# Three attention stages of one tower: weight loads at other places of the DMA queue, GpSimd's split in other halves, other orders of VectorE's last steps, and an order of its own for the last stage

### What does this kernel compute?

```python
h = tok(x)                       # embedding, 1 layer: attention, MLP with relu, post-norms
h = h + vit(layernorm(h))        # 8 layers: attention and MLP with gelu, pre-norms
h = h + ffn(layernorm(h))        # channel attention, then a mixture of 8 experts
h = h + l1_attn(layernorm(h))    # 1 layer: attention alone
h = h + l1_ffn(layernorm(h))     # a choice of one of 4 experts

# one layer of vit, 12 heads of 16
out = out + msa(ln(out, ln1_g, ln1_b), qw, qb, kw, kb, vw, vb)   # softmax(q k / 4) v
m = ln(out, ln2_g, ln2_b)
out = out + gelu(m @ w1.T + b1) @ w2.T + b2

# l1_attn
q, k, v = split(x @ W_qkv)
out = softmax(q k / 4) v
return out @ W_proj + b_proj
```

### What does the change do?

The MLP's input scale and bias (`ln2`) get a semaphore of their own and are loaded at the head of turn b = 2. The first MLP bias is loaded at the end of that turn instead of at its head, and the second MLP weight in turn b = 3, between a write and a read of maxima, instead of at the end of b = 2. GpSimd makes two of the four split steps, instead of one, ahead of the norm of turn b = 2, and the other two only after VectorE has used that norm; its addition of the MLP's output waits for the same. VectorE takes in vit the MLP's split before the first maxima, the MLP's output before the second norm, and in all stages the values before the negated maxima; in tok the MLP's output comes last. The stage l1 gets orders of its own on TensorE, ScalarE and VectorE (`short`), its first norm is computed one unit further ahead, and its write of the first maxima comes ahead of the reads of the parts.

```diff
@@ -278,7 +279,7 @@
 
             load(sp, mlp_loads, l, wm_loaded)
             if vit:
-                load_twice(sp, ln2, wd["ln2"], l, 2, wm_loaded)
+                load_twice(sp, ln2, wd["ln2"], l, 2, ln2_loaded)
 
         def load_compact(sp, l):
 
...
@@ -339,31 +340,40 @@
 
             def turn(i, b, l, first, last):
 
+                if not first and b == 2:
+                    sp.wait_ge(xn2_ready, 2 * l * B)
+                    load_twice(sp, ln2, wd["ln2"], l, 2, ln2_loaded)
                 if not first or b > 0:
-                    max_rows(i - 1, 1)
-                if not first and b == 2:
-                    sp.wait_ge(h_ready, l * B * FC)
-                    load_mlp(sp, l)
+                    write_max(i - 1, 1)
+                if not first and b == 3:
+                    sp.wait_ge(y_done, l * B)
+                    load(sp, w2_loads, l, w2_loaded)
+                if not first or b > 0:
+                    read_max(i - 1, 1)
                 if not first and b == 3:
                     sp.wait_ge(y_read, l * B)
                     load(sp, b2_loads, l, b2_loaded)
                 more = not last or b + 1 < B
                 if more:
                     write_parts(i + 1)
+                if l1:
+                    write_max(i, 0)
+                if more:
                     read_stacks(i + 1, (0,))
+                if not l1:
+                    write_max(i, 0)
+                if more:
+                    read_stacks(i + 1, (1,))
                 if not last and b == B - 2:
                     load(sp, ln_loads, l + 1, ln_loaded)
                     load_compact(sp, l + 1)
-                write_max(i, 0)
-                if more:
-                    read_stacks(i + 1, (1,))
                 read_max(i, 0)
                 if not last and b == B - 2:
                     sp.wait_ge(v_ready, (l + 1) * B)
                     load(sp, v_loads, l + 1, v_loaded)
                 if not first and b == 2:
-                    sp.wait_ge(y_done, l * B)
-                    load(sp, w2_loads, l, w2_loaded)
+                    sp.wait_ge(h_ready, l * B * FC)
+                    load(sp, mlp_loads, l, wm_loaded)
                 if not last and b == 4:
                     sp.wait_ge(w1_step, W1_STEPS * (l + 1))
                     load_twice(sp, w1, wd["w1"], l + 1, F, w1_loaded)
...
@@ -441,16 +452,19 @@
                 if vit and back2:
                     add(i - 2, att, att_ready, att_added, 0)
                 if l is not None:
-                    split_w1(l, (0,))
+                    split_w1(l, (0, 1))
                 if mlp and back2:
                     norm(1, pool2_step, i - 2, tok)
                 if l is not None:
-                    split_w1(l, (1, 2, 3))
+                    pool.wait_ge(xhat2_ready, i - 1)
+                    split_w1(l, (2, 3))
                 if tok and back3:
                     norm(2, pool3_step, i - 3, True)
-                if l1 and (loop or i + 2 < N):
-                    norm(0, pool_step, i + 2, False)
+                if l1 and i + 3 < N:
+                    norm(0, pool_step, i + 3, False)
                 if vit and back3:
+                    if loop or i <= N + 1:
+                        pool.wait_ge(xhat2_ready, i - 1)
                     add(i - 3, yb, y_read, x_ready, B)
 
             if vit:
...
@@ -459,6 +473,8 @@
             if not tok:
                 norm(0, pool_step, 0, False)
                 norm(0, pool_step, 1, False)
+            if l1:
+                norm(0, pool_step, 2, False)
             if vit:
                 pool.wait_ge(cleared, 1)
                 split_w1(0, (0, 1, 2, 3))
...
@@ -650,12 +666,62 @@
                 if t == T - 1 and FC - 1 in chunks:
                     last.then_inc(y_done, 1)
 
+            def short(i, c, c1, c2, c3, now, nxt, later, back1, back2):
+
+                if now:
+                    scores(i, c, 0)
+                if back1:
+                    scores_t(i - 1, c1, 0)
+                    max_t(i - 1, 1)
+                if back2:
+                    weighted(i - 2, c2, 2)
+                if nxt:
+                    project(i + 1, (0, 1), c3)
+                if now:
+                    scores(i, c, 1)
+                if back1:
+                    scores_t(i - 1, c1, 1)
+                if back2:
+                    output_t(i - 2)
+                if nxt:
+                    project(i + 1, (2,), c3)
+                if now:
+                    scores(i, c, 2)
+                if back1:
+                    scores_t(i - 1, c1, 2)
+                    weighted(i - 1, c1, 0)
+                if back2:
+                    normed_t(i - 2)
+                if now:
+                    max_t(i, 0)
+                    scores(i, c, 3)
+                if back1:
+                    scores_t(i - 1, c1, 3)
+                if back2:
+                    project_out(i - 2)
+                if now:
+                    scores(i, c, 4)
+                if back1:
+                    scores_t(i - 1, c1, 4)
+                    weighted(i - 1, c1, 1)
+                if later:
+                    input_t(i + 2)
+                if now:
+                    scores(i, c, 5)
+                if back1:
+                    scores_t(i - 1, c1, 5)
+                if nxt:
+                    values(i + 1, c3)
+
             def body(i, c):
                 loop = not isinstance(i, int)
                 now, nxt, later = loop or i < N, loop or i + 1 < N, loop or i + 2 < N
                 back1, back2 = loop or 1 <= i <= N, loop or 2 <= i <= N + 1
                 back3 = mlp and (loop or i >= 3)
                 c1, c2, c3 = (c - 1) % COPIES, (c - 2) % COPIES, (c + 1) % COPIES
+                if l1:
+                    short(i, c, c1, c2, c3, now, nxt, later, back1, back2)
+                    return
                 if now:
                     scores(i, c, 0)
                 if back1:
...
@@ -681,7 +745,7 @@
                     scores(i, c, 2)
                 if back3:
                     mlp_up(i - 3, (5,))
-                if mlp and back2:
+                if back2:
                     output_t(i - 2)
                 if back3:
                     mlp_down(i - 3, 0)
...
@@ -778,7 +842,8 @@
                     go(at[0:k, c, :], ps[0:k, 7, c * S:(c + 1) * S], ACT.Copy).then_inc(aT_ready, 1)
 
             def mlp_input_scaled(u):
-                act.wait_ge(wm_loaded, loads_of(u, NM))
+                if vit:
+                    act.wait_ge(ln2_loaded, loads_of(u, NG))
                 act.wait_ge(xT2_done, u + 1)
                 for c, k in (FULL if vit else KC):
                     src, dst = ps[0:k, 7 if vit else 5, c * S:(c + 1) * S], xn2[0:k, c, :]
...
@@ -789,17 +854,50 @@
 
             def hidden(u, chunks):
                 if 0 in chunks:
+                    act.wait_ge(wm_loaded, loads_of(u, NM))
                     wait_from(act, y_done, u)
                 for m in chunks:
                     act.wait_ge(h_done, u * FC + m + 1)
                     go(hid[:, m, :], ps[:, 5 + 2 * ((m + 1) % 2), 0:S], ACT.Relu if tok else ACT.Gelu,
                        bias=b1[:, m:m + 1]).then_inc(h_ready, 1)
 
+            def short(i, c, now, nxt, later, back1, back2):
+
+                if back1:
+                    max_kept(i - 1, 1)
+                    exps(i - 1, 0)
+                if back2:
+                    out_t(i - 2, 2)
+                if nxt:
+                    high_parts(i + 1, (0, 1))
+                if back1:
+                    exps(i - 1, 1)
+                if nxt:
+                    high_parts(i + 1, (2,))
+                if back1:
+                    exps(i - 1, 2)
+                    out_t(i - 1, 0)
+                if back2:
+                    normed(i - 2)
+                if now:
+                    max_kept(i, 0)
+                if back1:
+                    exps(i - 1, 3)
+                    exps(i - 1, 4)
+                    out_t(i - 1, 1)
+                if later:
+                    input_scaled(i + 2, (c + 2) % COPIES)
+                if back1:
+                    exps(i - 1, 5)
+
             def body(i, c):
                 loop = not isinstance(i, int)
                 now, nxt, later = loop or i < N, loop or i + 1 < N, loop or i + 2 < N
                 back1, back2 = loop or 1 <= i <= N, loop or 2 <= i <= N + 1
                 back3 = mlp and (loop or i >= 3)
+                if l1:
+                    short(i, c, now, nxt, later, back1, back2)
+                    return
                 if back1:
                     max_kept(i - 1, 1)
                 if vit:
...
@@ -1033,15 +1131,49 @@
                 link(affine(link, r2, r2, lambda t: at_tile(h, u, t), 2))
                 link.finished()
 
+            def short(i, c, now, nxt, later, back2):
+
+                if now:
+                    maxima(i, 0)
+                if nxt:
+                    low_parts(i + 1, (0, 1))
```

(58 more changed lines are left out.)

### What does the profiler show before the change?

How to read it: one execution, slowest core, us unless ns; L and a number is a source line. 1 busy time by engine, 2 the same in 40 slices (tenths; PEclk the granted TensorE clock), 3 DMA queues, 4 the chain that set the end, 5 groups by cost and what they waited for, 6 DMA issues and landing times. The chain is left out here.

```text
span 2929.4 us, 60112 instructions
## 1 busy us (share of the span) xinstructions
PE 2370.7 (81%) x17688; PEld 1859.4 (63%) x17688; DVE 1690.5 (58%) x4528; ACT 1491.6 (51%) x3068; POOL 576.4 (20%) x2121
## 2 busy tenths in 40 slices
PE   1798528998989989899898998947449827859998
PEld 0576415776767767677676776744349815539998
DVE  2566456777777777777777777632234545543222
ACT  0344216776767767677676776724114303433432
POOL 2012221233332233332323323210000010000000
PEclk9799757999999999999999999979659956879999
DMA  5331044545545455455555554300114224411000
GB/s 92 83 84 30 1 82 84 112 83 113 96 92 101 83 114 96 91 105 91 103 90 92 109 98 92 62 12 16 34 65 158 104 53 90 85 40 51 0 0 22
DMA packets 257347, 220.24 MB, mean 75 GB/s; under 512 B 75184, under 2 KB 248240, under 8 KB 257200
## 3 DMA queue, kind: packets, MB, share of 16 engines
q1 hardware_dynamic: 251440, 217.07, 35.8%
q0 software_dynamic: 768, 1.57, 0.4%
q10 hardware_dynamic: 4992, 0.02, 0.1%
HBM read 150.53 MB, written 68.03 MB: 75 GB/s over the span
## 5 line engine op out<-in xcount | busy, mean ns | idle before, releaser
L928 DVE TENSOR_REDUCE vit_mx<-vit_ps 128x4 f32<-128x1024 f32 x384 | 468.3, 1220 | 61.7 <-PE vit_ps L535 59.7
L767 ACT ACTIVATE vit_pt<-vit_ps 128x512 f32<-128x512 f32 x768 | 416.5, 594 | 96.3 <-PE vit_ps L556 93.9
L648 PE MATMUL vit_ps<-vit_w,vit_hid 128*128 128x192 f32 x1536 | 293.5, 335 | 0.6 <-ACT vit_hid L795 0.6
L648 PEld LDWEIGHTS vit_ps<-vit_w,vit_hid 128*128 128x128 f32 x1536 | 244.8, 190 | 22.4 <-issue 12.5
L535 PE MATMUL vit_ps<-vit_ks,vit_qs 48*128 48x256 f32 x1536 | 200.1, 340 | 49.6 <-DVE vit_mx L928 26.4
L81 POOL TENSOR_TENSOR vit_rt<-vit_rt 128x2 f32<-128x2 f32 x384 | 74.4, 194 | 842.8 <-DVE vit_rt L868 822.7
L795 ACT ACTIVATE vit_hid<-vit_ps,vit_b 128x256 f32<-128x256 f32 x384 | 181.0, 474 | 97.8 <-PE vit_ps L636 78.2
L574 PE MATMUL vit_ps<-vit_pt,vit_va 128*32 128x256 f32 x3072 | 218.2, 404 | 9.0 <-DVE vit_va L910 8.4
L535 PEld LDWEIGHTS vit_ps<-vit_ks,vit_qs 48*128 48x128 f32 x1536 | 119.4, 192 | 154.3 <-issue 79.5
L556 PE MATMUL vit_ps<-vit_qs,vit_ks 64*128 64x256 f32 x1536 | 182.5, 304 | 2.2 <-ACT vit_pt L767 2.2
L1916 ACT ACTIVATE ex_hid<-ex_ps,ex_b 128x256 f32<-128x256 f32 x192 | 91.1, 474 | 152.4 <-PE ex_ps L1862 152.4
(11 more groups left out here) (389 smaller groups left out, 5573.6 us busy)
## 6 DMA issues: line engine op xcount, KB each, us to landing
query_key_parts<-vit_cq SPq DMA_DIRECT2D x128, 384.0 KB, 3.1
vit_qs<-query_key_parts SPq DMA_DIRECT2D x384, 96.0 KB, 3.4
vit_ks<-query_key_parts SPq DMA_DIRECT2D x384, 96.0 KB, 4.5
moe_w<-in_moe_w_dram SPq DMA_DIRECT2D x16, 768.0 KB, 4.5
moe_w<-in_moe_w_dram SPq DMA_DIRECT2D x16, 576.0 KB, 4.9
query_key_parts<-tok_cq SPq DMA_DIRECT2D x16, 384.0 KB, 3.0
query_key_parts<-l_cq SPq DMA_DIRECT2D x16, 384.0 KB, 3.0
tok_qs<-query_key_parts SPq DMA_DIRECT2D x48, 96.0 KB, 3.1
```

Source lines behind the costliest of these rows:

```text
L648: last = mm(ps[:, 5, t * D:(t + 1) * D], hid[:, m, t * P:(t + 1) * P], w2[:, m, :], start=(m == 0), stop=(m == FC - 1))
L767: go(pt[:, hd, :, :].rearrange("p t s -> p (t s)"), ps[:, 3 + a, :], ACT.Exp, scale=SCALE).then_inc(p_ready, 1)
L928: v.tensor_reduce(mx[:, p // HALF, p % HALF, :], ps[:, 0:2, :].rearrange("p a (t s) -> p (a t) s", t=T), AX.X, ALU.max).then_inc(mx_done, 1)
```

### What were the times without the change?

| what | value |
|---|---|
| time, median of 3 (lowest to highest) | 2923.5 us (2921.5 to 2930.3) |
| the profiled execution: its time, its span | 2931.5 us, 2929.4 us |
| TensorE matmul, VectorE, ScalarE, GpSimd busy, whole span | 2370.7, 1690.5, 1491.6, 576.4 us |
| vit stage, 400 to 1940 us: TensorE busy, granted clock | 1394.5 of 1540 us, 0.95 |
| vit, 700 to 887 us (one layer): TensorE busy, granted clock | 172.8 of 187 us, 0.98 |
| last attention, 2430 to 2520 us: TensorE, VectorE, ScalarE busy, clock | 71.9, 48.8, 40.5 of 90 us, 0.77 |
| last attention: the same transpose (L546) of two turns that follow each other | starts at 2462.70 and 2485.85 us |
| VectorE's second normalisation in vit (L972): shortest, median, longest | 0.334, 0.341, 1.958 us |
| GpSimd's split steps that run by themselves (L433) | 1.80 us each |

### What happened to the run time?

The edit saved 1.0% of the run time.

| | before | changed |
|---|---|---|
| time, median (lowest to highest) | 2926.2 us (2921.5 to 2930.3) | 2897.2 us (2884.4 to 2902.2) |
| changed to before, 95% interval | | 0.990 (0.9866 to 0.9934) |
| profiled execution, span | 2929.4 us | 2898.0 us |
| GpSimd's first addition in vit to its last | 473.4 to 1924.8 us: 1451.5 us | 486.8 to 1905.5 us: 1418.6 us |
| vit, ordinary turn (median) | 22.1 us | 21.5 us |

The medians are of four runs each, the three of before among them. The kernel became 29 us faster. The table splits the 31.4 us between the two profiled spans, but for rounding: vit 32.9 us less, the last attention 11.4 us less, tok 11.9 us more, all else 1 us more. Inside vit the turn of the split gave back 7 times 5.6 = 39 us and the other turns together about 24 us, but the turn b = 6 took 31 us more (seven times 4.4).

What follows compares the result with a forecast made beforehand. TensorE was taken to set the pace where the change acts, with its waits to be won: 42 + 17 + 16 = 75 us off. A little was taken off for other limits, above all the DMA trip: 2855 us, range 2820 to 2890.

Steps and rivals of the forecast that it cites:

- the change of layer: Vit's turn of the split, at each of 7 layer changes: 6 of 7.9 us come back, 42 us in all.
- the other vit turns: Vit's other 57 turns: shorter TensorE waits, less a cost from later negated maxima, save 0.3 us each, 17 us.
- the last attention: Final attention stage: turns fall from 23.15 to about 21 us, 2 us in each of 8 turns, 16 us.
- In tok I expect nothing.: Tok stage: the change was expected to bring no gain; no loss was counted either.
- The 7.9 us that I wanted 6 of: Vit's turn of the split: 30.0 us against 22.1 us for an ordinary turn; 6 us of the difference come back.
- the clock would dip less: Vit's change of layer: TensorE's clock should dip less after a shorter wait; no separate size given.
- SyncE's part: Head of vit's turn of the split: SyncE no longer holds back the parts' writes, so keys should arrive in time; unsized.
- the two waits, 26.4 and 16.1 us: Vit's other 57 turns: TensorE's waits for the maxima and the split input, put at about 0.6 us a turn.
- TensorE's wait for the negated maxima: Last attention: 3.5 us of a 23.15 us turn, to be filled with score products and the weighted sum.
- the trip of the parts through DRAM: Last attention: now behind the write of the maxima, it then sets the turn at about 21 us.

### Why was the prediction wrong?

It gave 2855 us with a range of 2820 to 2890; measured were 2897.2 us (2884.4 to 2902.2). It expected 75 us of gains (42 at the change of layer, 17 in the other vit turns, 16 in the last attention). By the turns and stages of the two profiles the gains were 39 + 24 + 11 = 74 us. That the sums agree is partly luck, as each of the three was off, one of them upwards. What it left out were two losses, 31 us in vit's turn b = 6 and 12 us in tok, 43 us together.

**The main cause of the measured outcome.** The gain lies in vit and needs two parts of the change at once. One keeps GpSimd's work out of VectorE's normalisation: with only GpSimd's split order and waits undone the kernel took 2966.0 us, 69 us more than the changed one and 38 us more than the kernel before. The other keeps SyncE's loads in turns b = 2 and 3 from holding back the key parts: with only these loads put back it took 2938.0 us, 41 us more than the changed one. The gain came out at 29 us and not at 75 above all because a single load went to a worse place in the queue: with the norm's scale and bias alone loaded where they were before, in turn b = 6, the kernel took 2866.6 us, 31 us less than the changed one.

**The step that failed: the loads.** The prediction counted what the moved loads of turn b = 2 do and left out that the loads of turn b = 6 move too, from ahead of the reads of the key parts to behind them (`load(sp, ln_loads, l + 1, ln_loaded)` in the diff; the description of the change leaves this move out too). The load of the norm's scale and bias has a reader soon after: ScalarE stood for it 35.9 us in seven waits (4.7 us in six before), with the last exponentials behind it in its order, and TensorE behind those. The turn grew from 24.6 to 29.1 us. With that load alone back it took 24.3 us.

**"In tok I expect nothing."** This failed as well. VectorE's 2.5 us of output and statistics, put at the end of the turn, came ahead of the next turn's first maxima; tok took 210.0 us against 198.1. With that step alone put back tok took 195.4 us and the kernel 2888.2 us. TensorE's clock took a share: in a middle turn its granted clock was 0.94 with the late step and 1.00 before, and of the 2.8 us that the turn grew by about 1.7 are the same products at the lower clock.

**The change of layer: 42 us said, 39 measured.** The turn of the split fell from 29.5 to 23.9 us. The 7.9 us that I wanted 6 of were read off one turn; by the medians it was 7.4 us. The reason was right, VectorE's steps stretched beside GpSimd's. So was the remark that the clock would dip less: in one such turn TensorE's granted clock was 0.83 before and 1.00 after, and 2.6 of the 6.1 us that this turn gave back are the same products at the higher clock. But I named SyncE's part, the loads in turns b = 2 and 3, as something besides, and before its run gave it 1 to 2 us a turn. It is as necessary as the other: with GpSimd's split order and waits undone the turn took 29.0 us, with those loads put back 29.6 us. The two waits end so close together that their worth can't be added.

**The ordinary turns: 17 us said, about 24 measured, for another reason.** I put it down to VectorE's order, the MLP's output ahead of the norm and the earlier split, and took 0.3 of about 0.6 us a turn (the two waits, 26.4 and 16.1 us, are 0.75 us a turn over 57 turns). With that order kept and only the wait of GpSimd's addition for VectorE's normalisation taken out, the ordinary turn was 22.1 us as before and the kernel took 2922.3 us, so the wait is a condition of all of it. That the rest comes from VectorE's order was argued and not tested.

**The last attention: 16 us said, 11 measured, in other places.** TensorE's wait for the negated maxima went, as forecast (3.5 us was the longest of eight; the mean was 3.1), and the trip of the parts through DRAM took over, also as forecast, but at 22 to 24 us a turn in most turns and not at 21. Over the first seven turns the saving was 4.0 us; the rest, about 7.5 us, came after them, in the last stretch, which fell from 14.4 to 6.9 us. The step that failed here is the 21 us, and the traces put the difference beside TensorE's clock. In one turn of the changed kernel it took 9.9 us from the first score product to the write of the low parts, and the projection on that way, behind a wait of TensorE of 3.2 us, ran at a granted clock of 0.64 and took 3.14 us, where it took 2.00 us at 1.00 in the kernel before. In the six runs with one part put back, which all have the same program in this stage, six turns had a granted clock of 1.00 from one first score product to the next: they took 20.6, 20.6, 20.6, 20.7, 20.9 and 21.2 us. All other turns from the third on, those of the changed kernel included, had 0.85 to 0.93 and took 21.8 to 24.2 us. No run changes the clock alone, so this is read from the turns side by side and not tested.

**Two engines and one interface.** VectorE's tensor-scalar steps from SBUF to SBUF, 0.34 us alone, took 0.93 us beside an addition on GpSimd and up to 1.96 us beside a split step, while its maxima, read from PSUM, took 1.21 to 1.23 us throughout. The Trainium skill (SBUF — State Buffer, "Who interferes with whom") says that VectorE in its two-port modes and GpSimd take one pair of ports in turn for a whole instruction, and that a `tensor_reduce` never takes part in this on trn2. The traces agree with that in which instructions suffer; that the maxima are spared because of their operation, and not because they read PSUM, no run here tells. The same section of the Trainium skill says that the second of the two blocks fully while the first holds the ports. By the traces the end of the stretched step does follow the end of the other, but by 0.08 us (1116.44 against 1116.36 us) and not by the 0.34 us that it takes alone. No run here tells whether it had done most of its work by then or the recorded ends on GpSimd are rough.

### What carries over to other kernels?

When work is moved in a queue that is served in order, list every load in it with the instruction that reads it next and what stands behind that reader in its own engine's order: a 2 KB load behind six reads, once in each of seven layers, cost 31 us here, as much as the whole change brought. Where two waits end at nearly the same moment, undoing either alone shows the full loss (5.1 and 5.7 us in the turn of the split, where the whole change brought 5.6 us), so the losses can't be added and neither part can be credited alone. Keep GpSimd's tensor operations away from VectorE's SBUF steps on the critical path, even by an explicit wait, and look again whenever VectorE's order changes, because the order decides when GpSimd is set free. This kernel still has such a place: the addition of the attention's output starts beside VectorE's first normalisation, whose first step takes 0.97 us in each ordinary turn, before and after the change, and whose second, with the addition gone, takes 0.37 us. What a wait there would bring was not tested.

### What did the runs show of the hardware?

The stretching was larger than I had expected from a 1.00 us addition: with GpSimd's split order and waits undone, the median of the first step of VectorE's second normalisation was 0.93 us over the whole stage, against 0.345 us in the changed kernel, and four steps of 0.34 us became 6.5 us beside three split steps and an addition. The load of 2 KB, issued at 946.09 us behind six reads of 96 KB, let its reader start only at 950.78 us, 4.7 us later. With this load alone put back ahead of the reads of the key parts, but still behind the six reads of query parts, it took 3.5 to 4.1 us from issue to landing, against 1.6 us for a load of 1 KB that no reads stand just ahead of. So the old place did not make the load much faster. It made SyncE issue it earlier, 3.15 us after the first read of query parts instead of 6.45 us, and that took nearly all of the wait away: 5.2 us in six waits, against 35.9 us in seven.

In the changed kernel's last attention TensorE's clock fell behind a wait and not in it. The busy time of each engine, with TensorE's granted clock, in stretches of the last attention of the changed kernel: the wait for the key parts, the work right behind it, the projection, and what follows:

```profile
core 0: us, PE busy (x) PEld busy (x) DVE busy (x) ACT busy (x) POOL busy (x), PEclk, DMA share, GB/s
2468.40:2471.60 3.20, 0.02 (x1) 0.00 (x0) 0.87 (x4) 0.00 (x0) 0.00 (x0) 1.00 0.67 86
2471.60:2474.00 2.40, 2.36 (x25) 1.17 (x25) 1.22 (x1) 1.22 (x3) 0.00 (x0) 0.79 0.06 12
2474.00:2477.30 3.30, 3.30 (x14) 2.43 (x12) 0.00 (x0) 0.38 (x1) 0.00 (x0) 0.64 0.01 4
2477.50:2482.00 4.50, 3.76 (x42) 2.52 (x38) 3.71 (x9) 2.99 (x7) 0.00 (x0) 1.00 0.02 8
```

The engine did nothing for 3.2 us at a granted clock of 1.00. Then it worked at 0.79 and 0.64, so between its two levels of 2.4 and 1.2 GHz in the mean, and from 2477.50 us on it was back at 1.00. So behind a wait of 3.2 us the projection alone took about 1 us more (3.14 us, against 2.00 us at 1.00). The fall can come within a wait too: in the kernel before, TensorE was busy for 0.01 us from 2459.20 to 2462.70 us at a granted clock of 0.65, and the 3.30 us of work behind that ran at 0.50. Nor does every wait bring one: in the run with GpSimd's split order and waits undone, a turn with a wait of 2.8 us ahead of it and one of 2.8 us at its end kept 1.00 throughout and took 20.56 us.
